# Fused graph layers: order of the filling bodies, LayerNorm's apply on ScalarE instead of VectorE, and the place of the candidate's neighbour products

### Which function is being tuned?

```python
def block_stack(x, adj):                       # x: 64 graphs x 128 nodes x 256, adj: 128 x 128 of 0 and 1
    h = maximum(layernorm(x), 0)               # layer 0: graph attention ("gat")
    wh = h @ W
    e = leaky_relu((wh @ a1)[:, :, None] + (wh @ a2)[:, None, :], 0.2) * adj
    x = x + elu(softmax(e) @ wh + beta * wh)
    h = maximum(layernorm(x), 0)               # layer 1: attention with 8 heads ("att")
    q, k, v = h @ Wq + bq, h @ Wk + bk, h @ Wv + bv
    scores = q @ k.T / sqrt(32) + (1 - adj) * -1e9
    x = x + (softmax(scores) @ v) @ Wo + bo
    h = maximum(layernorm(x), 0)               # layer 2: gated recurrent network ("gru")
    for _ in range(3):
        a = adj @ h                            # av = [a, a]
        z = sigmoid(av @ w3.T + w3_b + h @ u3.T + u3_b)
        r = sigmoid(av @ w4.T + w4_b + h @ u3.T + u3_b)
        hv = tanh(av @ w5.T + w5_b + (r * h) @ u5.T + u5_b)
        h = (1 - z) * h + z * hv
    x = x + h
    h = maximum(layernorm(x), 0)               # layer 3: graph convolution ("conv")
    return x + (adj @ h) @ weight + bias
```

### Which lines change?

- LayerNorm's apply step for the `att` and `gru` norms moves from VectorE (subtract mean, multiply by 1/std; the rectifier came with the split) to ScalarE (one activation: scale, bias, rectifier), as the `gat` norm already did. GpSimd makes the negated mean times 1/std for it. VectorE's low half becomes a plain subtraction. In a steady body the `gru` normalisation now sits on ScalarE between `reset` and `rh_high`, and its rows are split later; the `att` normalisation stands at the end of the body, behind `layer_exp`, which moves there from the next body.
- In the filling bodies (`filling`: index below 0) the fresh group's work comes first on each engine, and the edge softmax before the splits of `wh`; in steady bodies the edge exponential moves later.
- SyncE turns the attention rows, probabilities and mixed rows ahead of the `gru` rows.
- TensorE: `gates_from_a` is cut in two, and in slots 1 and 2 the candidate's neighbour part (`candidate_from_a`) runs between them; slot 0 keeps its order.

```diff
@@ -475,6 +473,7 @@
                 self.load = one(g.shift(7))
                 self.fresh = one(g.shift(6))
                 self.mid = one(g.shift(5))
+                self.filling = isinstance(g.index, int) and g.index < 0
                 self.norm = one(g.shift(4))
                 self.front = one(g.shift(3))
                 self.now = one(g.shift(2))
...
@@ -572,21 +571,25 @@
                                        mixed_split[j][:].rearrange("p a f -> p (a f)")).then_inc(mixedT_in[j], 16)
 
             def body(now):
+                if now.front:
+                    if now.front.from_group(1):
+                        sp.wait_ge(v_ready, now.front.index * 2)
+                        settle(sp, s)
+                    turn_norm(att, now.front, att_rows, att_hT, att_hT_in)
+                if now.scored_last():
+                    turn_prob(now.scored_last())
+                if now.mixed_last():
+                    turn_mixed(now.mixed_last())
+                if now.mid and now.filling:
+                    turn_edges(now.mid)
+                if now.fresh and now.filling:
+                    turn_fresh(now.fresh)
                 if now.start:
                     st = streams[now.g.parity]
                     if now.vacated:
                         sp.wait_ge(r_sum, now.vacated.n * CHUNKS + 1)
                         settle(sp, s)
                     turn_norm(gru, now.start, st.rows, st.hT, st.hT_in)
-                if now.scored_last():
-                    turn_prob(now.scored_last())
-                if now.mixed_last():
-                    turn_mixed(now.mixed_last())
-                if now.front:
-                    if now.front.from_group(1):
-                        sp.wait_ge(v_ready, now.front.index * 2)
-                        settle(sp, s)
-                    turn_norm(att, now.front, att_rows, att_hT, att_hT_in)
                 if now.mixing(0):
                     turn_mixed(now.mixing(0))
 
...
@@ -599,15 +602,15 @@
                 if now.mixing(1):
                     turn_mixed(now.mixing(1))
 
-                if now.mid:
-                    turn_edges(now.mid)
                 if now.scored(1):
                     turn_prob(now.scored(1))
+                if now.mid and not now.filling:
+                    turn_edges(now.mid)
                 if now.mixing(2):
                     turn_mixed(now.mixing(2))
                 if now.before[2]:
                     turn_state(now.before[2])
-                if now.fresh:
+                if now.fresh and not now.filling:
                     turn_fresh(now.fresh)
                 if now.scored(2):
                     turn_prob(now.scored(2))
...
@@ -629,17 +632,10 @@
             def moments(norm, at):
                 dve.wait_ge(norm.stats_ready, (at.index + 1) * GROUP)
                 if at.from_group(1):
-                    dve.wait_ge(norm.rstd_step, at.index * 2)
+                    dve.wait_ge(norm.rstd_step, at.index * 4)
                 settle(dve, s)
                 for b in range(GROUP):
                     dve.bn_aggr(norm.moments[:, b, :], norm.stats[:, b, :]).then_inc(norm.moments_ready, 1)
-
-            def normalise(norm, at):
-                dve.wait_ge(norm.rstd_step, (at.index + 1) * 2)
-                settle(dve, s)
-                for b in range(GROUP):
-                    dve.tensor_scalar(normed[:, b, :], graph_x(at, b), norm.moments[:, b, 0:1], norm.rstd[:, b:b + 1],
-                                      ALU.subtract, ALU.mult).then_inc(norm.normed_ready, 1)
 
             def fresh_stats(at):
                 dve.wait_ge(k.x_in, (at.index + 1) * 16)
...
@@ -703,8 +694,7 @@
 
                 for c in range(CHUNKS):
                     dve.wait_ge(norm.rows_hi, at.index * CHUNKS + c + 1)
-                    dve.scalar_tensor_tensor(rows[:, LO, c], normed[:, :, half(c)], 0.0, rows[:, HI, c],
-                                             ALU.max, ALU.subtract).then_inc(norm.rows_lo, 1)
+                    dve.tensor_tensor(rows[:, LO, c], full[:, :, half(c)], rows[:, HI, c], ALU.subtract).then_inc(norm.rows_lo, 1)
 
             def a_low(step):
                 for c in range(CHUNKS):
...
@@ -795,17 +785,16 @@
 
             def body(now):
                 step, before = now.steps[0], now.before[0]
+                if now.fresh and now.filling:
+                    fresh_stats(now.fresh)
                 if now.mid:
                     edge_max(now.mid)
+                if now.mid and now.filling:
+                    edge_mask(now.mid)
                 if now.now:
                     v_low(now.now)
                 if step:
                     a_low(step)
-                if now.start:
-                    dve.wait_ge(att.rows_lo, (now.norm.index if now.norm else GROUPS) * CHUNKS)
-                    normalise(gru, now.start)
-                if now.start:
-                    rows_low(gru, now.start, streams[now.g.parity].rows)
                 if before:
                     renew(before)
                 if now.scored(0):
...
@@ -816,11 +805,14 @@
                 if now.ended:
                     finish(now.ended)
                 others(now, 0)
+                if now.start:
+                    rows_low(gru, now.start, streams[now.g.parity].rows)
                 if now.mid:
                     wh_low(now.mid)
+                if now.mid and not now.filling:
                     edge_mask(now.mid)
                 renorm(now, 0)
-                if now.fresh:
+                if now.fresh and not now.filling:
                     fresh_stats(now.fresh)
                 if now.scored(1):
                     mask(now.scored(1), 0)
...
@@ -867,12 +859,6 @@
                 others(now, 3)
                 if now.mid:
                     layer_out(now.mid)
-                if now.norm:
-                    if now.fresh:
-                        dve.wait_ge(gat.rows_lo, now.fresh.index + 1)
-                    if now.norm.from_group(4):
-                        dve.wait_ge(gru.rows_lo, (now.norm.index - 3) * CHUNKS)
-                    normalise(att, now.norm)
                 renorm(now, 3)
                 if now.late:
                     moments(gru, now.late)
...
@@ -937,10 +912,13 @@
             def rstd(norm, at):
                 pool.wait_ge(norm.moments_ready, (at.index + 1) * GROUP)
                 pool.tensor_tensor(norm.var_eps[:], norm.moments[:, :, 1], k.eps[:], ALU.add).then_inc(norm.rstd_step, 1)
-                pool.wait_ge(norm.rstd_step, at.index * 2 + 1)
+                pool.wait_ge(norm.rstd_step, at.index * 4 + 1)
                 if at.from_group(1):
-                    pool.wait_ge(norm.normed_ready, at.index * GROUP)
+                    pool.wait_ge(norm.full_ready, at.index * GROUP)
                 pool.tensor_tensor(norm.rstd[:], norm.var_eps[:], k.minus_half[:], ALU.pow).then_inc(norm.rstd_step, 1)
+                pool.tensor_tensor(norm.neg_mean[:], norm.moments[:, :, 0], k.minus_one[:], ALU.mult).then_inc(norm.rstd_step, 1)
+                pool.wait_ge(norm.rstd_step, at.index * 4 + 3)
+                pool.tensor_tensor(norm.neg_mean[:], norm.neg_mean[:], norm.rstd[:], ALU.mult).then_inc(norm.rstd_step, 1)
 
             def prob_low(x):
                 for h in range(2):
...
@@ -970,6 +950,10 @@
                     prob_low(now.scored_last())
                 if now.mixed_last():
                     mixed_low(now.mixed_last())
+                if now.mid and now.filling:
+                    edge_low(now.mid)
+                if now.fresh and now.filling:
+                    fresh_low(now.fresh)
                 if now.steps[0]:
                     rh_low(now.steps[0])
                 if now.mixing(0):
...
@@ -977,8 +961,8 @@
 
                 if now.before[1]:
                     change(now.before[1])
-                if now.fresh:
-                    fresh_rstd(now.fresh)
+                if now.fresh and not now.filling:
+                    rstd(gat, now.fresh)
                 if now.start:
                     first_state(now.start)
                 if now.before[1]:
...
@@ -1016,11 +1000,17 @@
 
         @block.scalar
         def _(act):
+            def normalise(norm, at):
+                act.wait_ge(norm.rstd_step, (at.index + 1) * 4)
+                settle(act, s)
+                for b in range(GROUP):
+                    act.activation(full[:, b, :], k.x[:, graph(at.index, b), :].rearrange("p a f -> p (a f)"), ACT.Relu,
+                                   scale=norm.rstd[:, b:b + 1], bias=norm.neg_mean[:, b:b + 1]).then_inc(norm.full_ready, 1)
+
             def rows_high(norm, at, rows):
-
-                act.wait_ge(norm.normed_ready, (at.index + 1) * GROUP)
-                for c in range(CHUNKS):
-                    act.activation(rows[:, HI, c], normed[:, :, half(c)], ACT.Relu).then_inc(norm.rows_hi, 1)
+                act.wait_ge(norm.full_ready, (at.index + 1) * GROUP)
```

(109 more changed lines are left out.)

### What does the profiler show before the change?

How to read it: one execution, slowest core, us unless ns; L and a number is a source line. 1 busy time by engine, 2 the same in 40 slices (tenths; PEclk the granted TensorE clock), 3 DMA queues, 4 the chain that set the end, 5 groups by cost and what they waited for, 6 DMA issues and landing times. The chain is left out here.

```text
span 1474.7 us, 29686 instructions
## 1 busy us (share of the span) xinstructions
PE 1190.5 (81%) x10214; PEld 695.4 (47%) x10214; DVE 1003.9 (68%) x2871; ACT 873.6 (59%) x1803; POOL 862.1 (58%) x779
## 2 busy tenths in 40 slices
PE   0246556799898989898989898989999999995576
PEld 0133334455454545454545454545455455442465
DVE  6235657677777687768777878777675655542797
ACT  1334664586666666666666666666666574442574
POOL 3222445667676657675757676757565575442685
PEclk9867777899999999999999999999999999998699
DMA  4221453535453536363626362524335344110023
GB/s 136 64 62 36 83 108 65 101 62 104 69 97 67 101 52 114 60 107 51 115 51 113 53 115 52 101 54 84 70 61 101 62 69 68 29 30 15 29 96 104
DMA packets 372601, 111.07 MB, mean 75 GB/s; under 512 B 352112, under 2 KB 372336, under 8 KB 372464
## 3 DMA queue, kind: packets, MB, share of 16 engines
q1 hardware_dynamic: 372464, 109.29, 39.2%
HBM read 12.79 MB, written 8.39 MB: 14 GB/s over the span
## 5 line engine op out<-in xcount | busy, mean ns | idle before, releaser
L61 PE MATMUL mid_gate_ps<-mid_aT,w_split 128*128 128x512 f16 x1152 | 266.3, 383 | 33.5 <-ACT mid_r L1095 33.3
L61 PEld LDWEIGHTS mid_gate_ps<-mid_aT,w_split 128*128 128x128 f16 x1152 | 108.0, 98 | 177.4 <-ACT mid_r L1095 52.9
L901 POOL TENSOR_TENSOR mid_rh<-mid_r,mid_rh 128x512 f16<-128x512 f32 x96 | 109.2, 1158 | 126.0 <-ACT mid_rh L1101 126.0
L1126 ACT ACTIVATE mid_score<-mid_score,mid_row_min 128x128 f32<-128x128 f32 x512 | 160.8, 396 | 6.3 <-DVE mid_row_min L750 6.3
L948 POOL TENSOR_TENSOR mid_prob<-mid_score,mid_prob 128x512 f16<-128x512 f32 x128 | 160.1, 1271 | 6.6 <-ACT mid_prob L1135 6.6
L890 POOL TENSOR_TENSOR mid_new<-mid_new,mid_h 128x512 f32<-128x512 f32 x96 | 121.3, 1279 | 54.5 <-ACT mid_new L1080 54.1
L750 DVE CUSTOM_DVE_ANT_0 mid_score<-mid_side_ps,mask_bias 128x128 f32<-128x128 f32 x512 | 113.7, 284 | 44.6 <-issue 29.6
L61 PE MATMUL mid_a_ps<-mid_aT,w_split 128*128 128x512 f16 x576 | 133.9, 383 | 5.1 <-DVE x_res L739 5.1
L61 PE MATMUL mid_gate_ps<-mid_hT,w_split 128*128 128x512 f16 x576 | 135.5, 386 | 0.0
L61 PE MATMUL mid_a_ps<-mid_rh,w_split 128*128 128x512 f16 x576 | 132.2, 379 | 0.4 <-POOL mid_rh L901 0.4
L1101 ACT CAST mid_rh<-mid_r 128x512 f16<-128x512 f32 x96 | 57.4, 618 | 124.8 <-DVE mid_r L719 124.8
(11 more groups left out here) (141 smaller groups left out, 2647.1 us busy)
## 6 DMA issues: line engine op xcount, KB each, us to landing
x_res<-in_x SPq DMA_DIRECT2D x16, 512.0 KB, 4.4
out<-x_res SPq DMA_DIRECT2D x16, 512.0 KB, 2.9
raw_weights<-in_weights SPq DMA_DIRECT2D x1, 3328.0 KB, 14.9
mid_probT<-mid_prob SPq DMA_TRANSPOSE x64, 4.5
mid_mixedT<-mid_mixed_split SPq DMA_TRANSPOSE x64, 2.6
rows<-in_rows SPq DMA_DIRECT2D x1, 512.0 KB, 3.8
mid_rows<-mid_hT SPq DMA_TRANSPOSE x32, 4.9
raw_weights<-in_weights SPq DMA_DIRECT2D x1, 256.0 KB, 2.7
```

Source lines behind the costliest of these rows:

```text
L61: last = pe.matmul(out, stationary(a, c), moving(b, c), start=start and c == 0 and n == 0, stop=stop and c == chunks - 1 and n == len(PART ...
L901: pool.tensor_tensor(rh[:, LO, c, :], r[:, c, :], rh[:, HI, c, :], ALU.subtract).then_inc(rh_lo, 1)
L1126: last = act.activation(score[x.parity][:, i, :], score[x.parity][:, i, :], ACT.Exp, scale=-1.0, bias=row_min[:, x.parity, i:i + 1])
```

### What were the times without the change?

| | |
|---|---|
| median of 3 runs | 1482.01 us (1477.34 to 1482.95) |
| profiled execution | 1476.57 us, span 1474.7 us |
| TensorE busy (PE) | 1190.5 us, 81% |
| VectorE busy (DVE) | 1003.9 us, 68% |
| ScalarE busy (ACT) | 873.6 us, 59% |
| GpSimd busy (POOL) | 862.1 us, 58% |
| TensorE busy, 37 to 295 us | 140.8 us of 258 |
| TensorE busy, 295 to 1180 us | 816.1 us of 885 |

### Faster or slower?

New time over old: 0.9651, so faster.

The changed kernel takes 1429.57 us (1429.21 to 1430.01, 4 runs), against 1482.48 us before: ratio 0.9651, 95% interval 0.9629 to 0.9672, or 52.9 us less. The profiled execution has a span of 1427.3 us.

A forecast was written before the change was run, and what follows sets the result against it. It took TensorE, idle mostly in waits for other engines, to bound the steady loop and one serial chain through all engines the filling. 1482 - 27 - 31 = 1424, taken as 1426 us for new waits; range 1400 to 1456.

The forecast's parts named there:

- -27 us in the steady loop: Steady loop: 15 us of waits for the reset gate's tanh plus 12 us for the new state go.
- -31 in the fill: Filling bodies: 6, 8 and 7 us in three bodies and 10 us in the next three.
- the products between the gates hide the tanh, 15 of 29.7 us: Steady loop, TensorE: the candidate's neighbour products (2.75 us) cover the reset gate's tanh in two of three slots; 15 us saved.
- only 2 us: Whole kernel: new waits eat a little of the gain, so 1426 us is taken instead of 1424.
- the normalisation leaves VectorE, 12 of 17.4 us: Steady loop, group's end: 1.37 us and row splits leave VectorE before the state update; 12 us of TensorE's wait go.
- filling bodies, -31 us: Filling loop: fresh statistics and rows overlap the edge softmax; period falls from 27.62 to about 19 us, 31 us saved.
- the third body, counted with 7 us: Filling loop: the last of three bodies expected to save 6, 8 and 7 us.
- The bodies with scores, for which 10 us were counted: The three bodies after the first three filling ones, held by score masks: 10 us saved together.
- The way in which it could have ended slower: ScalarE's exponential and attention normalisation delay neighbour products 4 us in 12 steady bodies, transpose stalls as long: 1520 us; slower 0.04.
- The second half of that forecast: Steady bodies, in the slower case: the late state transpose stalls TensorE as long as the delayed neighbour products, 4 us each.

### Why the predicted time was right and its steps were not

The prediction said 1426 us (1400 to 1456), and 1429.6 was measured. Its sum was -27 us in the steady loop, which it took to reach up to 1180 us, and -31 in the fill. Measured between the profiled executions, the fill gave 4.0 us, the nine steady bodies up to the last group's edge product 23.6 and the draining bodies behind it 19.2. The total came out by luck, by errors that cancel.

**The main cause.** Both LayerNorm normalisations (attention and recurrent) went from VectorE to ScalarE, and the recurrent group's rows no longer stand at the head of the body, ahead of the reset gate's tanh on ScalarE and of the state update on VectorE. With both parts in place, and the exponential of the first layer left in the next body, the kernel took 1392.5 us; with both normalisations given back to VectorE 1452.6; with the recurrent normalisation and its rows put back to their old place, still on ScalarE, 1453.3; and without either part 1464.8. So 72 us hang on the pair, and one part without the other brings about 12. Two smaller moves of this change are in the 72 as well, and no run separated them: the edge exponential's later place in steady bodies, and the order of SyncE's queue, which the run with the old place also put back. Nor did a run move one normalisation alone. The way from before to the changed kernel is then 1479.7, less 1.7 for TensorE's order, less 13.1 for the filling order, less 72.3 for the pair, plus 37.1 for the exponential's new place: 1429.7.

What the two parts relieve is seen in the trace of the kernel before. A usual body begins like this (start, duration, instruction):

```profile
738.87 1.38 DVE L641 TENSOR_SCALAR mid_normed<-x_res,mid_gru_moments,mid_gru_rstd 128x256 f32 x4
...
741.41 3.15 DVE L706 SCALAR_TENSOR_TENSOR mid_rows<-mid_normed,mid_rows 128x512 f16<-128x512 f32 x2 [1.16 <-ACT mid_rows L1023]
...
742.83 2.76 PE L61 MATMUL mid_gate_ps<-mid_aT,w_split 128*128 128x512 f16 x12 [0.40 <-ACT mid_r L1095]
...
744.49 2.71 DVE L727 SCALAR_TENSOR_TENSOR mid_new<-mid_z,mid_new 128x512 f32<-128x512 f32 x2
...
747.86 1.25 PE L1340 MATMUL mid_a_ps<-identity,mid_h 128*128 128x128 f32 x8 [2.26 <-DVE mid_h L731]
```

The normalisation is short, but VectorE waits 1.16 us for ScalarE's half of the rows and splits them for 3.15 us before the state update (744.49) begins, and TensorE waits 2.26 us for the new state. Seven of the nine steady bodies have a normalisation of about 1.4 us like this one. In the other two it takes 4.75 and 4.80 us:

```profile
665.67 2.34 POOL L935 TENSOR_TENSOR x_res<-x_res,mid_gat_y 128x1024 f32 x1 [3.75 <-ACT mid_gat_y L1073]
666.01 4.80 DVE L641 TENSOR_SCALAR mid_normed<-x_res,mid_gru_moments,mid_gru_rstd 128x256 f32 x4
...
666.15 2.76 PE L61 MATMUL mid_gate_ps<-mid_aT,w_split 128*128 128x512 f16 x12 [0.20 <-DVE mid_aT L712]
667.97 2.37 POOL L948 TENSOR_TENSOR mid_prob<-mid_score,mid_prob 128x512 f16<-128x512 f32 x2
670.90 1.15 ACT L1023 ACTIVATE mid_rows<-mid_normed 128x512 f16<-128x512 f32 x2 [4.51 <-DVE mid_normed L641]
...
672.25 1.26 ACT L1095 ACTIVATE mid_r<-mid_gate_ps,bias_r 128x512 f32<-128x512 f32 x2
...
672.98 4.24 PE L61 MATMUL mid_gate_ps<-mid_aT,w_split 128*128 128x512 f16 x12 [4.07 <-ACT mid_r L1095]
```

VectorE's four instructions at L641 take 4.80 us while GpSimd works beside them (2.34 and 2.37 us, up to 670.34). ScalarE has to make the rows' high half (670.90) ahead of the reset gate's tanh (672.25), so that tanh starts 3.34 us after its products are done (666.15 and 2.76). TensorE waits 4.07 us, the longest of these waits, and its next twelve products take 4.24 us instead of 2.76. The attention normalisation at a body's end is the steadier cost: it took 4.95 or 4.96 us in each of the nine steady bodies, nearly all of it beside GpSimd, and ScalarE sat idle about 5 us each time before the attention rows that need it.

**The clock is part of it.** One steady body before and one of the changed kernel with the first layer's exponential left in the next body, 1392.5 us (length; busy time and instructions of TensorE, its weight loads, VectorE, ScalarE, GpSimd; granted clock; DMA):

```profile
729.94:804.63 74.69, 69.06 (x591) 39.41 (x590) 56.80 (x164) 49.43 (x105) 49.87 (x44) 0.95 0.45 82
```

```profile
684.53:752.75 68.22, 65.83 (x591) 38.32 (x590) 52.34 (x157) 54.05 (x114) 51.32 (x47) 1.00 0.52 90
```

The same 591 products take 69.06 us at a mean granted clock of 0.95 and 65.83 at 1.00. Of the 6.5 us between the bodies 3.2 are that. Over the nine steady bodies it is 613.4 us at 0.97 against 594.9 at 1.00, so 18.5 of the 43.3 us between these two kernels there are TensorE's busy time. In the body before the change TensorE waits 2.26 us for the new state (to 747.86) and 1.22 us for the masks (to 750.33), and the 24 products at 752.24 then take 4.64 us, where the same 24 take 2.78 us at full clock in another body; the mean granted clock of the stretch was 0.59, so the lower of the clock's two levels, 1.2 GHz, was granted for most of it. The longest wait of the other body is 1.03 us.

**Step "the products between the gates hide the tanh, 15 of 29.7 us".** Missed. Putting the candidate's neighbour products between the gates was to save 15 us of the waits for the reset gate's tanh. The waits did shrink by 17.3 us over the whole span (33.3 to 16.0), but with that order alone the kernel took 1478.0 us, 1.7 less than before: the rest came back as waits for k, the candidate's tanh and r*h, for which the sum had only 2 us. In the changed kernel the order even cost 14.5 us: without it 1415.0 us. The code's order offers a reason: the order takes 2.75 us of products from behind the mix of the edges, and so that much time from ScalarE's chain of exponential, normalisation, rows and tanh that starts there. With the exponential taken out of that chain, the order cost nothing (1392.5 us with it, 1396.0 without, no clear difference).

**Step "the normalisation leaves VectorE, 12 of 17.4 us".** The direction was right, and the wait for the new state at a group's end did fall, from 21.4 to 4.0 us. But the term was far too small: the pair of which it is a part brings 72 us. It was priced at the 1.37 us of the recurrent normalisation in one body, which is its usual time. Left out were the two bodies in which it takes three times as long, the attention normalisation of 4.95 us, and the tanh on ScalarE that waits behind the rows. The single instructions of the kernel before (duration in ns: shortest, median, longest):

```profile
L641 DVE TENSOR_SCALAR mid_normed<-x_res,mid_att_moments,mid_att_rstd x40: 401/1246/1356, 285.9 to 952.1; 128x256 f32 x24, 128x256 f32<-128x256 f32 x16
L641 DVE TENSOR_SCALAR mid_normed<-x_res,mid_gru_moments,mid_gru_rstd x39: 401/408/2159, 297.3 to 959.9; 128x256 f32 x24, 128x256 f32<-128x256 f32 x15
```

On ScalarE the same work has no such spread:

```profile
L1007 ACT ACTIVATE mid_full<-x_res,mid_gru_neg_mean,mid_gru_rstd x40: 587/588/594, 297.6 to 937.8; 128x256 f32 x24, 128x256 f32<-128x256 f32 x16
```

The Trainium skill ("SBUF — State Buffer", section "SBUF: two separate sides") says that VectorE and GpSimd share a pair of ports by an exclusive lock: a GpSimd instruction, or a VectorE one in a two-port mode, holds the pair to its end once it has it, and ScalarE waits for neither. The trace agrees: 4.80 us beside GpSimd's instructions of 2.34 and 2.37 us, 1.37 where VectorE ran alone for most of it, and 587 to 594 ns always on ScalarE. No row shows in which mode VectorE's instructions ran.

**Step "filling bodies, -31 us".** Missed. The time from the second to the third edge product fell as forecast, from 27.62 to 18.48 us. But the third body, counted with 7 us, gained nothing: with TensorE's order and the filling order alone it took 28.79 us against 28.02 before. The bodies with scores, for which 10 us were counted, gained nothing either and lost a part. That kernel gained 14.8 us, 13.1 of them by the filling order. In the changed kernel most of this went too: its exponential at the body's end costs the fill 13.8 us (282.8 against 269.1), and 4.0 of the 31 us were left.

**A term put at nothing: the draining bodies.** The sum had nothing for them by name. They gave 19.2 us, and the pair of above gives them 21.4 (423.8 without it, 402.4 with it and the exponential left).

**The way in which it could have ended slower.** It was named: ScalarE with the exponential and the attention normalisation ahead of the candidate's tanh. It was real and the largest loss of the change, 37.1 us (1429.6 against 1392.5). But it was priced at 4 us in each of 12 bodies behind the fill, 48 us, and all bodies behind the fill lost 21.4; the fill, for which it was not priced, lost 13.8. With the exponential taken away the attention normalisation still stands ahead of that tanh, and the wait falls from 23.1 to 4.4 us. The second half of that forecast, that a late transpose of the recurrent rows would stall TensorE, did not come: it was issued 6.81 us ahead of its use instead of 16.91, and no wait names it.

### What carries over to other kernels?

An engine that runs its program in order turns one slow instruction into a wait of everything behind it, so ask of each wait which instruction stands ahead of the releaser on its own engine; the releaser's name alone led to the wrong fix here. Price every instruction that a change moves, and each by its spread over bodies, not by one row: the same four instructions took 1.4 or 4.8 us here. And take a change of many parts apart: here one part cost 37 us and hid in a gain of 53.

### What did the hardware show that was not expected?

Four fp32 normalisations of 128x256 on VectorE took 1.37 us with GpSimd idle for most of them and 4.75 to 4.96 us with GpSimd at work beside them. Twelve products behind a wait of 4.07 us took 4.24 us instead of 2.76, at a mean granted clock of 0.64 in that stretch, and 22 of the 47 us between the spans before and after the change are TensorE's busy time.
